# Experts' weights and patterns prepared in twelve steps each, and the rows' low parts made on VectorE

## What was changed

The weights of one layer are split in twelve pieces: ScalarE makes a high piece in each of slots 6 to 17, GpSimd a low piece in each of slots 8 to 19. `spread`, `part` and `order` are laid in twelve operations, one in each of slots 20 to 31; they now outlive the routing block. The bfloat16 identity is made once with the constants. GpSimd's part of the routing block is gone; VectorE makes the eight low tiles of the rows, five after its chain and three after its copies.

```diff
                 def slot(t):
-                    if later is not None and t.off in (12, 14, 16):
-                        later.split_low(pool, (t.off - 12) // 2)
-                    if later is not None and t.off == 18:
-                        later.lay_spread(pool)
                     for q in range(NQ):
+                        if later is not None and q == 1 and 8 <= t.off < 20:
+                            later.split_low(pool, t.off - 8)
+                        if later is not None and q == 1 and 20 <= t.off < 32:
+                            if topk:
+                                wait(pool, p_ready, t.plus(-1), NQ, NQ)
+                            else:
+                                wait(pool, kbd_ready, t, NQ, NQ)
+                            later.lay_pattern(pool, t.off - 20)
...
-                        if later is not None and q == 2 and t.off in (8, 9, 10):
-                            later.split_high(act, t.off - 8)
+                        if later is not None and q == 2 and 6 <= t.off < 18:
+                            later.split_high(act, t.off - 6)
...
+    def piece(self, n):
+        width = self.E * self.F // 4
+        return self.halves[n // 4], slice(width * (n % 4), width * (n % 4) + width)
+
     def split_low(self, pool, n):
-        whole, high, low = self.halves[n]
+        (whole, high, low), cols = self.piece(n)
         pool.wait_ge(self.hi_ready, n + 1)
-        pool.tensor_tensor(low[:], whole, high[:].bitcast(F32), ALU.subtract).then_inc(self.lo_ready, 1)
-
-    def lay_spread(self, pool):
...
+        pool.tensor_tensor(low[:, cols], whole[:, cols], high[:, cols].bitcast(F32), ALU.subtract)\
+            .then_inc(self.lo_ready, 1)
+
+    def lay_pattern(self, pool, step):
+
+        if self.shares:
+            return
+        if step == 0:
+            op = pool.memset(self.spread[:], 0.0)
+        elif step == 10:
+            op = pool.memset(self.part[:], 0.0)
+        elif step == 11:
+            op = pool.iota(self.order[:], pattern=[[-1, self.E]], base=self.E, channel_multiplier=0,
+                           allow_small_or_imprecise_dtypes=True)
+        else:
+            n, part = divmod(step - 1, 3)
...
+        op.then_inc(self.spread_set, 1)
+        pool.wait_ge(self.spread_set, step + 1)
...
-                @block.gpsimd
-                def _(pool):
-                    pool.memset(part[:], 0.0).then_inc(base_set, 1)
-                    pool.iota(order[:], pattern=[[-1, E]], base=E, channel_multiplier=0,
-                              allow_small_or_imprecise_dtypes=True).then_inc(base_set, 1)
-                    for u in range(NT):
-                        pool.wait_ge(hi_ready, u + 1)
-                        pool.tensor_tensor(xT_lo[:, u, :], xT_all[:, u, :], xT_hi[:, u, :].bitcast(F32), ALU.subtract)\
-                            .then_inc(lo_ready, 1)
...
-                    then(dve.tensor_copy(identb[:], c.ident[:]))
...
-                    dve.wait_ge(base_set, 2)
...
+                    def low_part(u):
+                        dve.wait_ge(hi_ready, u + 1)
+                        dve.tensor_tensor(xT_lo[:, u, :], xT_all[:, u, :], xT_hi[:, u, :].bitcast(F32), ALU.subtract)
+
+                    for u in range(NT - 3):
+                        low_part(u)
                     dve.wait_ge(wt_done, 1)
                     flat = wT[:].rearrange("p u t -> p (u t)")
                     for n in range(NWT):
...
                             dve.tensor_copy(flat[:, 1024 * n:1024 * n + w], WT[n][0:32 * PARTS, 0:w])\
                                 .then_inc(wt_copied, 1)
+                    for u in range(NT - 3, NT):
+                        low_part(u)
```

More of the change, by code:

```diff
@@ L131, in constants @@
     c.flip = sb("flip", [P, P])
+    c.identb = sb("identb", [P, P], BF16)
     c.identbig = sb("identbig", [P, P], BF16)
@@ L176, in _ @@
             dve.wait_ge(built, 15)
+            dve.tensor_copy(c.identb[:], c.ident[:]).then_inc(vbuilt, 1)
             dve.tensor_scalar(c.identbig[:], c.ident[:], BIG, None, ALU.mult).then_inc(vbuilt, 1)
@@ L179, in _ @@
                 .then_inc(vbuilt, 1)
-            dve.wait_ge(vbuilt, 2)
+            dve.wait_ge(vbuilt, 3)
             dve.tensor_tensor(c.quadmask[:], c.halfmask[:, 0:QH], c.halfmask[:, QH:], ALU.add).then_inc(vbuilt, 1)
@@ L1829, with __init__ @@
 class ExpertWeights:
-    def __init__(self, nc, ctx, name, wgate, wup, wdown):
+    def __init__(self, nc, ctx, name, wgate, wup, wdown, NB, whole_ctx, like=None):
         E, _, F = wgate.shape
@@ L1835, in __init__ @@
         self.E, self.F = E, F
+        self.NW = NC // (F // P if F % P == 0 else 1)
+        self.span = P if F % P == 0 else F
+        self.shares = like is not None and (like.E, like.F) == (E, F)
+        if self.shares:
+            self.spread, self.part, self.order = like.spread, like.part, like.order
+        else:
+            self.spread = whole_ctx.enter_context(
+                nc.sbuf_tensor(f"{name}_spread", [32 * ROUTE_PARTS, self.NW, P], BF16))
+            self.part = whole_ctx.enter_context(nc.sbuf_tensor(f"{name}_part", [P, NB, ROUTE_PARTS, 32], BF16))
+            self.order = whole_ctx.enter_context(nc.sbuf_tensor(f"{name}_order", [P, E], F32))
         self.gate = ctx.enter_context(nc.sbuf_tensor(f"{name}_w_gate", [P, E, F], F32))
@@ L1850, in __init__ @@
                        (self.down[:].rearrange("p c d -> p (c d)"), self.down_hi, self.down_lo)]
-        self.NW = NC // (F // P if F % P == 0 else 1)
-        self.span = P if F % P == 0 else F
-        self.spread = ctx.enter_context(nc.sbuf_tensor(f"{name}_spread", [32 * ROUTE_PARTS, self.NW, P], BF16))
         self.hi_ready = ctx.enter_context(nc.semaphore(f"{name}_w_hi_ready"))
@@ L1856, in __init__ @@
         self.spread_set = ctx.enter_context(nc.semaphore(f"{name}_spread_set"))
+    def piece(self, n):
+        width = self.E * self.F // 4
+        return self.halves[n // 4], slice(width * (n % 4), width * (n % 4) + width)
     def split_high(self, act, n):
-        whole, high, _ = self.halves[n]
+        (whole, high, _), cols = self.piece(n)
         act.wait_ge(self.loaded, 48)
-        act.activation(high[:], whole, ACT.Copy).then_inc(self.hi_ready, 1)
+        act.activation(high[:, cols], whole[:, cols], ACT.Copy).then_inc(self.hi_ready, 1)
@@ L1863, in split_low @@
     def split_low(self, pool, n):
-        whole, high, low = self.halves[n]
+        (whole, high, low), cols = self.piece(n)
         pool.wait_ge(self.hi_ready, n + 1)
-        pool.tensor_tensor(low[:], whole, high[:].bitcast(F32), ALU.subtract).then_inc(self.lo_ready, 1)
-    def lay_spread(self, pool):
-        pool.memset(self.spread[:], 0.0).then_inc(self.spread_set, 1)
-        pool.wait_ge(self.spread_set, 1)
-        for n in range(ROUTE_PARTS):
-            rows = self.spread[32 * n:32 * n + self.E]
[L1873 to L1882, removed]
@@ new lines, in split_low @@
+        pool.tensor_tensor(low[:, cols], whole[:, cols], high[:, cols].bitcast(F32), ALU.subtract)\
+            .then_inc(self.lo_ready, 1)
+    def lay_pattern(self, pool, step):
+        if self.shares:
+            return
[6 more added lines that the diff above has]
+                           allow_small_or_imprecise_dtypes=True)
+        else:
+            n, part = divmod(step - 1, 3)
+            rows = self.spread[32 * n:32 * n + self.E]
+            if part == 0:
+                op = pool.memset(rows, 1.0)
+            elif part == 1:
+                op = pool.affine_select(out=rows, in_=rows, compare_op=ALU.is_ge, fill=0.0, base=0,
+                                        pattern=[[P, self.NW], [1, P]], channel_multiplier=-self.span)
+            else:
+                op = pool.affine_select(out=rows, in_=rows, compare_op=ALU.is_ge, fill=0.0, base=self.span - 1,
+                                        pattern=[[-P, self.NW], [-1, P]], channel_multiplier=self.span)
+        op.then_inc(self.spread_set, 1)
+        pool.wait_ge(self.spread_set, step + 1)
@@ L1983, in experts @@
             prob = rsb("prob", [P, NB, E])
-            order = rsb("order", [P, E])
             best = rsb("best", [P, 2, NB])
@@ L1991, in experts @@
             weight = rsb("weight", [P, NB, E])
-            part = rsb("part", [P, NB, PARTS, 32], BF16)
-            identb = rsb("identb", [P, P], BF16)
+            part, order = weights.part, weights.order
             WT = [b[:].bitcast(BF16) for b in c.banks[3:7]]
             hi_ready = sem("hi_ready")
-            lo_ready = sem("lo_ready")
             shifted = sem("shifted")
@@ L2004, in experts @@
             wt_copied = sem("wt_copied")
-            base_set = sem("base_set")
             WB_PER = 1024 // P
@@ L2024, in _ @@
                         mm = pe.transpose(WT[b // WB_PER][0:32 * PARTS, P * (b % WB_PER):P * (b % WB_PER) + P],
-                                          part[:, b, :, :].rearrange("p n e -> p (n e)"), identb[:])
```

(5 more changed lines are left out.)

## The program it belongs to

```python
x = layernorm(x + attn(x, ...))            # 16 heads; layer 0: top 32 of 128 scores; layer 1: causal
x = layernorm(x + xattn(x, ctx, ...))      # layer 1: top 64
x = layernorm(x + ffn(x, ...))
# ffn: two of eight experts per token
probs = softmax(x @ router)                # (B, S, 8)
w, idx = top_k(probs, 2)                   # layer 0: w = softmax(w)
full = sum(one_hot(idx) * w[..., None])    # (B, S, 8)
h = silu(x @ gate[e]) * (x @ up[e])        # F = 256 in layer 0, 176 in layer 1
y = sum_e full[e] * (h @ down[e])
```

## Where the time went without the edit

| what | before |
|---|---|
| time, median of 3 (lowest to highest) | 2920.84 us (2915.66 to 2923.48) |
| profiled execution: its time, its span | 2929.14 us, 2927.4 us |
| busy share: PE, DVE, ACT, POOL | 74%, 83%, 60%, 71% |
| layer 0 self-attention: plain slots; slots with a weights' low part | 26.37 us; 28.23 us |
| layer 1 self-attention: plain slots; pairs of slots with a low part | 8.0 us; 17.3 us |
| layer 1 self-attention: the three slots with a high part, together | 29.2 us |
| layer 0 routing: VectorE's first operation to the first matmul's product read | 1196.63 to 1226.26 us |

### Profiler output for the unedited kernel

How to read it: one execution, slowest core, us unless ns; L and a number is a source line. 1 busy time by engine, 2 the same in 40 slices (tenths; PEclk the granted TensorE clock), 3 DMA queues, 4 the chain that set the end, 5 groups by cost and what they waited for, 6 DMA issues and landing times. The chain is left out here.

```text
span 2927.4 us, 75246 instructions
## 1 busy us (share of the span) xinstructions
PE 2176.9 (74%) x24633; PEld 1412.5 (48%) x24633; DVE 2422.7 (83%) x10884; ACT 1770.7 (60%) x5736; POOL 2087.6 (71%) x2662
## 2 busy tenths in 40 slices
PE   5766675666765999599978879567767776753998
PEld 2333332333323666477755556345545455532776
DVE  7999999899993998667655778599999999995666
ACT  3445443444444888455536768588888888863444
POOL 5777878777774777466645787489998999964555
PEclk8787777787777999799988999798898989875999
DMA  2000000000002333000004323000000000000000
GB/s 68 7 9 9 8 7 8 9 7 9 8 6 74 107 103 105 4 5 8 8 18 125 96 88 95 20 15 18 18 18 18 18 18 18 18 12 6 4 12 15
DMA packets 217996, 89.29 MB, mean 31 GB/s; under 512 B 88338, under 2 KB 208804, under 8 KB 217508
## 3 DMA queue, kind: packets, MB, share of 16 engines
q1 hardware_dynamic: 217508, 83.66, 10.5%
HBM read 56.32 MB, written 27.28 MB: 29 GB/s over the span
## 5 line engine op out<-in xcount | busy, mean ns | idle before, releaser
L2190 POOL TENSOR_TENSOR L_ffn_hid_lo<-L_ffn_hid,L_ffn_hid_hi 128x512 fp32r<-128x512 f32 x216 | 280.2, 1297 | 227.0 <-ACT L_ffn_hid_hi L2267 227.0
L515 POOL TENSOR_SCALAR L_attn_keep<-L_attn_s,L_attn_top 128x128 f32<-128x128 f32 x512 | 301.1, 605 | 190.0 <-DVE L_attn_top L963 189.2
L1378 POOL TENSOR_SCALAR L_xattn_keep<-L_xattn_s,L_xattn_cut 128x128 f32<-128x128 f32 x512 | 340.1, 680 | 66.3 <-DVEq L1718 66.0
L680 PE MATMUL bank<-ident,L_attn_p 128*128 128x128 f32 x1024 | 182.5, 307 | 234.8 <-POOL L_attn_p L519 234.7
L963 DVE MAX8 L_attn_top<-L_attn_work 128x8 f32<-128x128 f32 x1536 | 331.7, 278 | 0.0
L680 PEld LDWEIGHTS bank<-ident,L_attn_p 128*128 128x128 f32 x1024 | 136.2, 157 | 380.4 <-POOL L_attn_p L519 367.2
L2327 DVE TENSOR_TENSOR L_ffn_prod<-L_ffn_silu,bank 128x512 f32<-128x512 f32 x216 | 148.2, 686 | 155.3 <-PE bank L2205 141.0
L2277 ACT ACTIVATE L_ffn_silu<-bank 128x512 f32<-128x512 f32 x216 | 129.5, 599 | 240.6 <-PE bank L2205 239.2
L972 DVE MATCH_REPLACE8 L_attn_work<-L_attn_top,L_attn_work 128x128 f32<-128x128 f32 x1024 | 270.7, 276 | 0.0
L847 ACT ACTIVATE L_attn_s<-bank 128x512 f32<-128x512 f32 x128 | 76.5, 597 | 218.0 <-PE bank L665 218.0
L1470 PE MATMUL bank<-L_xattn_k_bd,L_xattn_q 128*128 128x512 f32 x256 | 152.8, 681 | 60.8 <-POOL L_xattn_k_bd L1395 30.0
(11 more groups left out here) (328 smaller groups left out, 7618.9 us busy)
## 6 DMA issues: line engine op xcount, KB each, us to landing
L_xattn_parts<-L_xattn_split SPq DMA_DIRECT2D x32, 256.0 KB, 2.2
L_attn_parts<-L_attn_split SPq DMA_DIRECT2D x32, 256.0 KB, 2.0
L_xattn_k_st<-L_xattn_parts SPq DMA_DIRECT2D x96, 64.0 KB, 2.0
L_xattn_q_st<-L_xattn_parts SPq DMA_DIRECT2D x96, 64.0 KB, 2.0
L_attn_k_st<-L_attn_parts SPq DMA_DIRECT2D x96, 64.0 KB, 2.0
L_attn_q_st<-L_attn_parts SPq DMA_DIRECT2D x96, 64.0 KB, 2.0
x_after<-L_attn_x_new SPq DMA_DIRECT2D x64, 64.0 KB, 1.5
L_xattn_x_tok<-x_after SPq DMA_DIRECT2D x64, 64.0 KB, 1.9
```

The source lines that it names most:

```text
L515: op = pool.tensor_scalar(keep[:, h, :], s_sb[:, j, h, :], least, None, ALU.is_ge)
L680: mm = pe.transpose(PT[j % 2][:, P * h:P * h + P], p_sb[:, j, h, :], c.ident[:])
L1378: op = pool.tensor_scalar(keep[:, h, :], s_sb[:, b.par, j, h, :], cut[:, j, h:h + 1], None, ALU.is_ge)
L2190: pool.tensor_tensor(hid_lo[:, n % 2, :], hid[:, n % 2, :], hid_hi[:, n % 2, :].bitcast(F32), ALU.subtract).then_inc(hid_lo_ready, 1)
```

## Measured

Faster: a run takes 1.5% less time than it did.

The kernel after took 2876.77 us, median of four runs (2874.89 to 2878.23), against 2921.76 us before: a ratio of 0.9849, with a 95% interval of 0.9832 to 0.9866, or 45 us less (39 to 49). A later set of runs of the same two kernels gave 0.9844 (0.9824 to 0.9864).

A forecast was written before the change was run, and what follows sets the result against it. VectorE's top-k was taken to set layer 0's 26.4 us slot, a nearly full ScalarE layer 1's 8.0 us. Savings of 12.9 (layer 0), 12.4 (layer 1) and 14 (routing) summed to 39 us: 2882 us, range 2868 to 2898.

The forecast's parts named there:

- The pattern: Self-attention slot 18: GpSimd's one lump cost 7.2 us in layer 0, 12.5 in layer 1; cut in twelfths, layer 0's is saved.
- The weights: Three low-part slots of GpSimd per self-attention: 1.9 us each in layer 0, 1.3 us per pair of slots in layer 1.
- The term that was mis-sized in layer 1: Layer 1 self-attention: GpSimd feeds the chain from split through DRAM to keys, so 4 of 16.4 us stay unsaved.
- add up to the same and move nothing: Self-attentions: ScalarE's high parts in pieces cost the same in sum as before, so no gain or loss.
- Routing: Routing block: the cast's 2.7 us and 5.7 us of eight slowed VectorE operations return; net 7.0 us per layer, 14 in all.
- the 1.4 us allowed: Routing block's end: three of VectorE's eight low tiles, 0.7 us each, end 1.4 us after ScalarE's copies.
- The way to be slower: Self-attentions: no slack, every visit lengthens its slot, some 30 us in layer 0, 26 in layer 1; 2934 us; slower 0.03.

## Afterwards

### Why the prediction was right

The forecast was 39 us less, 2882 us; 45 were measured (2876.77 us), with an interval of 39 to 49. The main cause of the outcome stands as forecast: work that stood in lumps in GpSimd's fixed order of instructions held up the slots of both self-attentions, and beside VectorE's routing chain it slowed that chain. By the traces, 34 of the 51 us between the two profiled executions come from the two self-attentions and 16 from the two routing stretches. Done alone, the pattern in steps gave a ratio of 0.9917, the weights in pieces 0.9953 and the new routing block 0.9948; the three gains add to 53 us, each known to some 5 us, and the whole was measured at 45. By the traces, 1.3 us of that difference are shorter plain slots of layer 0, which both the first and the second of these kernels have; the rest is not resolved.

**The pattern.** The forecast took GpSimd's slack for the measure: slot 18, which held the whole pattern, would lose its 7.2 us in layer 0 and 12.5 in layer 1, and the steps would cost nothing in layer 0. With the pattern alone in steps layer 1's slot 18 took 8.00 us in place of 21.59, and its attention 12.6 us less. In layer 0 the term was too small: the slot after it was long too (27.83 us against 26.36), so that the lump had cost 8.7 us. The trace of before shows how: TensorE waited 10.20 us for GpSimd's probabilities, and VectorE, otherwise full, then stood idle for 4.09 and 3.44 us.

**The weights.** The forecast gave each low lump 1.9 us in layer 0 and 1.3 in layer 1, and saw only GpSimd's queue in it. The size held; the picture was half. In layer 0 a 128x4 tensor_scalar of VectorE took 2.05 us, until GpSimd's operation ended. With that one operation replaced by a reduce that does not wait, and the lumps left, slots 12 to 17 were still 5.6 us too long, where they had been 5.7: VectorE then idled for late scores. GpSimd's late work alone is therefore enough for the loss; the wait of the tensor_scalar looks enough by the trace, and was not isolated. Cutting the lump removed both.

**The term that was mis-sized in layer 1** is the 4 us that the forecast left to GpSimd's pieces there. They cost nothing: with the low pieces moved away from slots 8 to 18, these took the same 8.38 us as with them, and slot 19 of the kernel after, which holds a low piece and no high one, took 7.96. That ScalarE's high parts "add up to the same and move nothing" nearly held: 29.2 - 24.0 = 5.2 us for the three long ones, twelve times 0.38, or 4.6 us, for the pieces. So the kernel after carries 4.6 us of excess where the forecast left 9.2, which is the miss in layer 1 (17.2 us gained, 12.4 forecast). The reason given for ScalarE was wrong: it was called nearly full, and was busy for 6.6 of a plain slot's 8.0 us and for 6.95 of 8.38 with a piece. Its piece costs 0.38 us because it stands ahead of a copy for which TensorE waits, 1.02 us in place of 0.64.

**Plain slots of layer 0.** No term was given for them. Slots 20 to 30 took 26.22 us on average after, where they had taken 26.36, and four tensor_scalars in each took 240 ns on average in place of 291; slots 3 to 11, most of them ahead of GpSimd's pieces and lumps, hardly changed (26.31 for 26.33). Where a reduce stands for the tensor_scalar in the kernel before, plain slots take 26.11 us. That its shorter wait is the reason in the kernel after too is argued, not isolated. Plain slots and the stage's ends make up the rest of layer 0's 17.1 us (8.7 + 5.7 + some 2.7).

**Routing.** Forecast 7.0 us a layer; the two stretches became 8.0 and 8.4 us shorter, but not all of that is the block's. The chain lost 8.4 us as reckoned: 2.7 of the cast and 5.7 of eight slowed operations. The block's tail, from the chain's end to the first expert matmul, grew from 5.97 to 7.13 us in layer 0 and from 5.98 to 6.84 in layer 1 (7.13 in a second trace), a little less than the 1.4 us allowed. That is 7.2 to 7.5 us a layer, close to the forecast. The other 0.7 and 0.8 us lie behind the first expert matmul, in the experts' first tile; kernels that kept the old routing block had the shorter time there as well (58.75 to 58.94 us in layer 0, for 59.67 in the trace of before and 58.94 after; 48.3 to 50.4 in layer 1, for 50.31 and 49.55), so they are not counted as a gain of the block. With the low rows given back to GpSimd, and all else of the change kept, the slowed operations took 0.92 to 1.37 us again and the two stretches grew by 4.9 and 4.7 us.

On that contention the Trainium skill, in "SBUF — State Buffer", section "Who interferes with whom", says that a VectorE instruction with two SBUF inputs contends with a GpSimd instruction that reads SBUF, and that copies, casts and tensor_scalars, in a mode that takes both of VectorE's ports, can be blocked for the whole of a GpSimd instruction. The traces agree on both: 0.42 against 1.37 us for the products, and in layer 1 a cast of 2.70 us that ended at 2682.49 us as GpSimd's memset ended at 2682.41; the like cast among the constants, with no GpSimd work beside it, took 0.23 us. The Trainium skill says there too that a tensor_reduce never contends on this chip. In these traces it took 0.42 us with GpSimd at work beside it and without.

**The way to be slower** was that every visit lengthens its slot in full. It did not happen because GpSimd's visits stayed under the slack; only ScalarE's cost something, 0.38 us each in layer 1. It is real beyond the slack: with two pieces of GpSimd in one slot of layer 1, 2.4 us in all, the slots took 0.42 us more each and GpSimd was busy for 97% of them.

### What to carry to other kernels

Before cutting preparation work into pieces, read the slack of an engine's slot from the lumps that are there: a lump's length less what its slot and the next one were longer. Here that gave 2.6 and 2.2 us in layer 0 (4.5 less 1.9, 10.9 less 8.7) and 1.9 and 1.7 in layer 1 (3.2 less 1.3, 14.2 less 12.5); GpSimd's pieces of 0.9 to 1.4 us then cost nothing, and 2.4 us in one slot of layer 1 cost 0.42. It is a cautious measure and not an exact one: in layer 0 a slot near the stage's end took 3.93 us without loss.

A busy share does not tell what a piece will cost. ScalarE was busy for 83% of the slots with a piece, and each piece of 0.51 us still cost 0.38, because it stood ahead of a copy that TensorE waited for; see what follows the piece on its engine, and who waits for that. When one long GpSimd operation both delays its own later work and makes a VectorE operation wait, removing only the wait that the profile shows uncovers the other; shorten the operation instead.

### What the runs showed of the hardware

A VectorE tensor_scalar on 128x4 elements, which took 0.15 us at best, took 2.05 us beside a GpSimd subtraction and ended with it; a tensor_reduce of the same size in its place took at most 0.24 us. GpSimd's memset of 1408 bfloat16 elements per partition took 1.26 us on 8 partitions and 1.27 us on 96. In layer 1 of before, TensorE's mean granted clock, whose levels are 1.2 and 2.4 GHz (0.5 and 1.0), was 0.86 in slot 18 with the pattern's lump, where it was busy for 12.3 of 21.6 us, and 0.50 in the short slot after it; the two slots that followed had 0.96 and 1.00, and slots 23 to 26 of the kernel after 1.00.
